# Attention scores computed transposed, with the mask and the row maxima added by matmuls, and ScalarE writing both copies of each relu

**Profile.** How to read it: one execution, slowest core, us unless ns; L and a number is a source line. 1 busy time by engine, 2 the same in 40 slices (tenths; PEclk the granted TensorE clock), 3 DMA queues, 4 the chain that set the end, 5 groups by cost and what they waited for, 6 DMA issues and landing times.

```text
span 679.5 us, 12226 instructions
## 1 busy us (share of the span) xinstructions
PE 620.1 (91%) x4204; PEld 548.9 (81%) x4204; DVE 553.7 (81%) x1162; ACT 244.0 (36%) x341; POOL 282.6 (42%) x224
## 2 busy tenths in 40 slices
PE   5976889979999989989999999989999999999993
PEld 3775679869879879869979879778888888898793
DVE  4888997997999999997999995976768668768770
ACT  2352332352243252252243242245245235334430
POOL 3364244235136225225136132123675647557471
PEclk9997789998989989997999999999999999999997
DMA  7698100000000000000000000155542551552410
GB/s 248 245 234 196 63 14 20 31 0 31 31 0 31 31 0 31 31 0 31 31 0 31 31 1 32 40 187 218 193 170 101 197 199 56 204 186 98 165 43 13
DMA packets 25782, 58.85 MB, mean 87 GB/s; under 512 B 4704, under 2 KB 16992, under 8 KB 22944
## 3 DMA queue, kind: packets, MB, share of 16 engines
q1 hardware_dynamic: 19568, 44.77, 19.7%
q0 software_dynamic: 4896, 12.87, 5.5%
q10 hardware_dynamic: 1296, 0.93, 0.5%
HBM read 40.27 MB, written 17.60 MB: 85 GB/s over the span
## 4 chain that ended last, share of the span: by engine, by line
PE 58%; DVE 22%; issue 15%; ACT 1%; DMA 1%; DVEq 0%; POOLq 0%; SPq 0%
PE ps L1103 27%; PE ps L1081 10%; DVE hh L733 7%; PE ps L1019 5%; PE ps L1041 4%; DVE SC L654 4%; PE ps L969 3%; DVE Zn L704 3%; DVE hl L735 2%; PE ps L989 2%; PE ps L1002 2%; PE ps L1059 1%; PE ps L950 1%; PE ps L1028 1%; PE ps L1117 1%
## 5 line engine op out<-in xcount | busy, mean ns | idle before, releaser
L488 ACT ACTIVATE hf<-ps,b_cur 128x512 f32<-128x512 f32 (+1 forms) x136 | 91.7, 675 | 180.4 <-PE ps L1081 123.1
L340 POOL TENSOR_TENSOR SC<-SC,mx 128x1024 f32<-128x1024 f32 x32 | 63.2, 1975 | 203.1 <-DVE mx L657 203.1
L735 DVE TENSOR_TENSOR hl<-hf,hh 128x512 fp32r<-128x512 f32 (+1 forms) x136 | 129.0, 949 | 4.7
L1103 PE MATMUL ps<-odd_w2h,hh 128*128 128x256 f32 x384 | 110.3, 287 | 6.1 <-DVE hl L735 6.1
L1103 PE MATMUL ps<-odd_w2h,hl 128*128 128x256 f32 x384 | 107.9, 281 | 0.0
L1103 PE MATMUL ps<-odd_w2l,hh 128*128 128x256 f32 x384 | 107.8, 281 | 0.0
L733 DVE CAST hh<-hf 128x512 fp32r<-128x512 f32 (+1 forms) x136 | 73.5, 541 | 29.9 <-ACT hf L488 29.8
L1103 PEld LDWEIGHTS ps<-odd_w2h,hh 128*128 128x128 f32 x384 | 72.5, 189 | 8.5 <-issue 4.5
L1019 PEld LDWEIGHTS ps<-vcur,PT 128*128 128x128 f32 x512 | 65.3, 204 | 15.6 <-issue 12.0
L1019 PE MATMUL ps<-vcur,PT 128*128 128x34 f32 x512 | 66.5, 288 | 8.7 <-DVE slot_i L722 8.6
L1103 PEld LDWEIGHTS ps<-odd_w2l,hh 128*128 128x128 f32 x384 | 72.5, 189 | 0.3
(11 more groups left out here) (179 smaller groups left out, 1332.1 us busy)
## 6 DMA issues: line engine op xcount, KB each, us to landing
stage<-in_L_ffn_w_dram SPq DMA_DIRECT2D x18, 1024.0 KB, 5.8
sorted_rows<-fill SPq DMA_DIRECT2D x1, 4626.0 KB, 26.1
shared_region<-sorted_rows SPq DMA_DIRECT2D x9, 514.0 KB, 6.2
X<-in_x_dram SPq DMA_DIRECT2D x8, 512.0 KB, 3.8
resid<-X SPq DMA_DIRECT2D x8, 512.0 KB, 2.6
X<-in_L_ffn_w_dram SPq DMA_DIRECT2D x1, 2048.0 KB, 19.0
stage<-in_L_ffn_sw_dram SPq DMA_DIRECT2D x2, 1024.0 KB, 6.1
crow_cur<-crow SPq DMA_DIRECT2D x9, 128.0 KB, 2.0
```

The costliest lines, as they stand in the source:

```text
L340: g.tensor_tensor(sc, sc, mx[:, i % 2, :].unsqueeze(2).broadcast_to([P, H, KEYS]), ALU.subtract).then_inc(s["p_sub"], 1)
L488: a.activation(hf[:, c % 2, 0:n], ps[:, up_bank(c, routed), 0:n], ACT.Relu, bias=b1_cur[:, c:c + 1]).then_inc(s["a_hf"], 1)
L735: v.tensor_tensor(hl[:, c, 0:n], hf[:, c % 2, 0:n], hh[:, c, 0:n].bitcast(F32), ALU.subtract).then_inc(s["v_hl"], 1)
L1103: last = T.matmul(banks[d % len(banks)][:, 0:C], hid[:, c, P * d:P * d + P], at[kind][:, c, :], start=(n == 0), stop=(n == 3 * HC - 1))
```

**Old kernel.**

| what | value |
|---|---|
| time, median of 3 runs | 681.64 us (677.95 to 684.22) |
| the profiled execution | 679.5 us span |
| busy: PE, DVE, ACT, POOL | 620.1, 553.7, 244.0, 282.6 us |
| one round of the batch loop: the slots of two batches are added up at 204.61 and 254.81 us | 50.2 us |
| first batch: the loop's first transposes on TensorE start at | 72.18 us |
| POOL `L340` (subtract maxima) | 32 x 1975 ns |
| ACT `L488` (relu) | 136 x 675 ns |
| DVE `L733`, `L735` (high, low copy of the relu) | 136 x 541 ns, 136 x 949 ns |

**Computes.**

```python
Q = layernorm(x) @ WQ + bQ;  K = ctx @ WK + bK;  V = ctx @ WV + bV
scores = einsum('bhqd,bhkd->bhqk', Qh, Kh) / sqrt(16)
scores = where(mask == 0, -1e9, scores)          # mask depends on (b, q, key)
attn = softmax(scores, axis=-1)
x = x + merge_heads(attn @ Vh) @ WO + bO
xf = layernorm(x)
top1 = argmax(softmax(xf @ gate_w.T))            # 2 experts
masked = xf[None] * one_hot(top1).T[:, :, None]
routing_output = sum_e relu(masked[e] @ w1[e] + b1[e]) @ w2[e] + b2[e]
shared = relu(xf @ sw1 + sb1) @ sw2 + sb2
x = x + routing_output + shared
```

**Patch.** The softmax's maxima are now taken from scores of the high parts alone (`scores`), made with queries on the partitions as before; a matmul of a 0/1 mask tile with a constant matrix adds -2^60 to the barred keys ahead of them in the same PSUM group. VectorE reduces these banks directly (`maxima`), and the negated maxima are laid out and transposed (`maxima_rows`, `maxima_T`). The scores proper are computed a second time with keys on the partitions (`scores_T`), in eight groups of two heads x 64 keys by 512 queries, each from a mask matmul, three matmuls on 32 rows and one on 8 rows that adds the maxima. ScalarE takes the exponential of each from PSUM into `PT`, and the values use that. GpSimd's subtraction, ScalarE's copy and the transposes of the probabilities are gone, and so is VectorE's minimum. ScalarE writes the relu twice, to `hf` and to `hh`, and VectorE makes the low copy only. The mask is loaded per batch, the first batch uses the split products, and the low parts of the shared weights are made later.

```diff
 (GpSimd)
-            def subtract_max(b, i):
-                pool.wait_ge(s["v_max"], b * 4 + i + 1)
-                sc = SC[:, i % 2, :].rearrange("p (h k) -> p h k", k=KEYS)
-                g.tensor_tensor(sc, sc, mx[:, i % 2, :].unsqueeze(2).broadcast_to([P, H, KEYS]),
-                                ALU.subtract).then_inc(s["p_sub"], 1)
...
-                subtract_max(b, 0)
-                subtract_max(b, 1)
...
-                subtract_max(b, 2)
-                subtract_max(b, 3)
...
             attention(0, True)
             keys_build(1, False)
-            shared_low("2", stage2)
+            shared_low("1", shared1)
+            shared_low("2", shared2)
+            values_of(1)
 (ScalarE)
+            def maxima_T(b):
+                act.wait_ge(s["t_mx"], b + 1)
+                a.activation(mT[:], Zb[0], ACT.Copy).then_inc(s["a_mT"], 1)
+            def expo(b, half):
+                for r in range(4 * half, 4 * half + 4):
+                    act.wait_ge(s["t_sT"], b * 8 + r + 1)
+                    a.activation(PT[:, r, :], ps[:, 2 + r % 4, :], ACT.Exp).then_inc(s["a_exp"], 1)
...
                 a.activation(hf[:, c % 2, 0:n], ps[:, up_bank(c, routed), 0:n], ACT.Relu, bias=b1_cur[:, c:c + 1]).then_inc(s["a_hf"], 1)
+                a.activation(hh[:, c, 0:n], ps[:, up_bank(c, routed), 0:n], ACT.Relu, bias=b1_cur[:, c:c + 1]).then_inc(s["a_hh"], 1)
 (VectorE)
-            def masked_max(b, i, first):
...
-                v.tensor_tensor(sc, Sb.rearrange("p s (h k) -> p (s h) k", k=KEYS),
-                                cap[:, bass.ds(b * TB + i, 1), :].broadcast_to([P, H, KEYS]), ALU.min).then_inc(s["v_min"], 1)
-                dve.wait_ge(s["v_min"], b * 4 + i + 1)
-                v.tensor_reduce(mx[:, i % 2, :], sc, AX.X, ALU.max).then_inc(s["v_max"], 1)
+            def barred_keys(b):
...
+                v.tensor_scalar(barred[:], barred_i[:], 0.0, None, ALU.is_equal).then_inc(s["v_bar"], 1)
+            def maxima(b, i):
+                dve.wait_ge(s["t_s"], b * 4 + i + 1)
+                v.tensor_reduce(mx[:, i, :], score_banks[i].rearrange("p s (h k) -> p (s h) k", k=KEYS),
+                                AX.X, ALU.max).then_inc(s["v_max"], 1)
+            def maxima_rows(b):
+                dve.wait_ge(s["v_max"], b * 4 + 4)
+                for st in range(2):
+                    last = v.tensor_scalar(mx_rows.rearrange("p i (t g q) -> p i t g q", t=2, g=2)[:, :, st, :, 0:HEADS8],
+                                           mx[:, :, HEADS8 * st:HEADS8 * st + HEADS8].unsqueeze(2).broadcast_to([P, TB, 2, HEADS8]),
+                                           -1.0, None, ALU.mult)
+                last.then_inc(s["v_mx"], 1)
-                v.tensor_copy(hh[:, c, 0:n], hf[:, c % 2, 0:n]).then_inc(s["v_hh"], 1)
-                dve.wait_ge(s["v_hh"], f * 8 + c + 1)
...
+                    ffn_in_low(f)
+                    maxima(b, 1)
+                    hidden_low(f, 0)
+                    maxima(b, 2)
+                    hidden_low(f, 1)
+                    gate(f, 0)
+                    maxima(b, 3)
+                    maxima_rows(b)
+                    hidden_low(f, 2)
...
 (TensorE)
+                for st in range(2):
+                    q = slice(64 * st, 64 * st + 64)
+                    T.matmul(banks[:, st, :], barred[q, P * i:P * i + P], bar[q, :, :].rearrange("p j n -> p (j n)"),
+                             start=True, stop=False, skip_group_check=True)
                 for k in range(KC):
                     for st in range(2):
                         q = slice(64 * st, 64 * st + 64)
-                            for n, (qq, kk) in enumerate(((qTh, kbh), (qTh, kbl), (qTl, kbh))):
-                                last = T.matmul(Sb[:, st, C * k:C * k + C], qq[q, k, P * i:P * i + P],
-                                                kk[q, k, :, :].rearrange("p j n -> p (j n)"), start=(n == 0), stop=(n == 2))
+                        last = T.matmul(banks[:, st, C * k:C * k + C], qTh[q, k, P * i:P * i + P],
+                                        kbh[q, k, :, :].rearrange("p j n -> p (j n)"), start=False, stop=(k == KC - 1),
+                                        skip_group_check=True)
-            def probs_T(b, i, first):
...
-                        last = T.transpose(A[hlf][:, P * j:P * j + P], SC[:, i % 2, P * q:P * q + P], ident[:])
+            def maxima_T(b):
+                pe.wait_ge(s["v_mx"], b + 1)
+                for i in range(TB):
+                    last = T.transpose(Zb[0][:, P * i:P * i + P], mx_rows[:, i, :], ident[:])
+                last.then_inc(s["t_mx"], 1)
+            def scores_T(b, half):
...
+                for g in range(4):
+                    q = slice(64 * (g % 2), 64 * (g % 2) + 64)
+                    T.matmul(ps[:, 2 + g, :], bar[q, 0:2, :].rearrange("p j n -> p (j n)"), barred[q, :],
+                             start=True, stop=False)
+                for kk, qq in ((kzh, qTh), (kzl, qTh), (kzh, qTl)):
+                    for g in range(4):
+                        q = slice(32 * g, 32 * g + 32)
+                        T.matmul(ps[:, 2 + g, :], kk[q, half, :, :].rearrange("p j n -> p (j n)"), qq[q, half, :],
+                                 start=False, stop=False)
+                pe.wait_ge(s["a_mT"], b + 1)
+                for g in range(4):
+                    q = slice(32 * g, 32 * g + HEADS8)
+                    T.matmul(ps[:, 2 + g, :], head_row[q, half, :, :].rearrange("p j n -> p (j n)"), mT[q, :],
+                             start=False, stop=True).then_inc(s["t_sT"], 1)
...
                 else:
                     shared_in_T(f)
-                scores(b, 1, first)
...
+                    scores(b, 1)
+                    pe.wait_ge(s["v_max"], b * 4 + 1)
                     up(f, 0)
+                    scores(b, 2)
                     up(f, 1)
+                    scores(b, 3)
                     up(f, 2)
-                probs_T(b, 0, first)
-                scores(b, 2, first)
...
+                    maxima_T(b)
                     up(f, 3)
+                    scores_T(b, 0)
...
                     up(f, 4)
                     up(f, 5)
+                    scores_T(b, 1)
+                    rank(f)
...
                     up(f, 6)
                     up(f, 7)
+                    for i in range(TB):
+                        values(b, i)
                     down(f, 0)
                     z_T(b)
```

More of the change, by code:

```diff
@@ L44, in attention_and_routed_ffn @@
     NOBODY = 1 << 20
-    MASKED = -1e9
+    BARRED = -2.0 ** 60
+    HEADS8 = H // 2
     EPS = 1e-5
@@ L107, in attention_and_routed_ffn @@
         hf = sb("hf", [P, 2, S])
+        with ExitStack() as first_life:
+            wk, wv, wq, wo = [first_life.enter_context(nc.sbuf_tensor(n, [P, KC, C], F32)) for n in ("wk", "wv", "wq", "wo")]
+            fill = first_life.enter_context(nc.sbuf_tensor("fill", [P, ROW], F32))
         hh = sb("hh", [P, HC, S], F32R)
+        with ExitStack() as first_life:
+            shared1 = first_life.enter_context(nc.sbuf_tensor("shared1", [P, KC, HID], F32))
+            shared2 = first_life.enter_context(nc.sbuf_tensor("shared2", [P, HC, C], F32))
         hl = sb("hl", [P, HC, S], F32R)
@@ new lines, in keys_build @@
+                pool.compute_val(b * 4 + 2)
+                pool.wait_ge(s["p_kb"], 2)
+                pool.wait_ge(s["p_kb"], b * 4 + 2)
+                g.tensor_tensor(kzl[:], kb.unsqueeze(2).broadcast_to([P, KC, 2, KEYS]), kzh[:, :, :, :].bitcast(F32),
+                                ALU.subtract).then_inc(s["p_kb"], 1)
+                pool.compute_val(b * 4 + 3)
+                pool.wait_ge(s["p_kb"], 3)
+                pool.wait_ge(s["p_kb"], b * 4 + 3)
+                g.tensor_tensor(kzl[:], kzl[:, :, :, :].bitcast(F32), two, ALU.mult).then_inc(s["p_kb"], 1)
@@ L343, in scatter, with values_of @@
+            def values_of(b, first=False):
+                if not first:
+                    pool.compute_val(b * 4)
+                    pool.wait_ge(s["t_z"], 4)
+                    pool.wait_ge(s["t_z"], b * 4)
+                g.tensor_copy(vcur[:], vblk[:, bass.ds(b, 1), :].rearrange("p b w -> p (b w)")).then_inc(s["p_vc"], 1)
             def scatter(f):
@@ L798, in attention @@
                     norm2(0, True)
-                    masked_max(1, 0, False)
+                    maxima(1, 0)
                 else:
-                    hidden_split(f, 7)
-                    normalise(b, 3)
+                    ffn_in_low(f)
[7 more added lines that the diff above has]
+                    hidden_low(f, 2)
+                    gate(f, 1)
+                    choose(f)
+                    hidden_low(f, 3)
+                    if not last:
+                        norm1_stats(b + 1)
+                    hidden_low(f, 4)
                     if not last:
                         norm1_root(b + 1)
+                    hidden_low(f, 5)
+                    slots(f)
```

(99 more changed lines are left out.)

393 lines of the change are left out of this document (166 added, 227 removed).

**Forecast.** The prediction took the batch loop as nearly TensorE-bound (busy 48.2 of 50 us). From 681.6 us it took 13 for the loop, 5 for the first batch and 3 for the routed stage: 660 us, range 642 to 680.

**After the run.** Change in run time: +6.0%.

The changed kernel takes 722.26 us (median of 4 runs, 721.50 to 722.84) against 682.93 us of the kernel before on the same chips: a ratio of 1.0602, 95% interval 1.0544 to 1.0660, so 6% slower. The profiled execution spans 721.0 us, 41.5 us more than the 679.5 us of before.

What follows compares the result with a forecast made beforehand.

Steps and rivals of the forecast that it cites:

- The net is about -1 us: TensorE per batch: 3.6 us of transposes and 1.5 of scores saved, 0.45 of transposes and 3.2 to 4.5 of matmuls added.
- The way named as strongest to end slower: Batch loop: 32-row matmuls do not overlap, adding 5 us a batch, about 695 us in all; chance of any slower result 0.12.
- VectorE freed by some 10 us a round: Batch loop: VectorE loses four minima of 1.2 us, eight casts and collisions with GpSimd, some 10 us.
- A stall of 3 us before the maxima: Batch loop: TensorE has three up steps of 1.40 us while VectorE does reductions, low copies and a gate; stall 3 us.
- Altogether a round takes about 48.3 us: Batch loop: a round takes about 48.3 us instead of 50.2, 13 us gained over seven rounds.
- The first batch loses its long serial steps ... some 5 us earlier: First batch: without its long serial steps it reaches the loop some 5 us earlier than 72 us.
- The routed stage gains 3 us: Routed stage: some 3 us gained, little because TensorE waits little and ScalarE needs 2 x 0.68 us beside 1.40 of matmuls.

**Why the prediction was wrong.**

The forecast was 660 us, 13 us gained in the batch loop, 5 in the first batch and 3 in the routed stage. The kernel took 722.3 us. In the profiled executions the loop lost 21.2 us, the first batch 19.3, and the rest 1.0.

**The main cause** is the order in which the changed kernel puts its work. It has three parts. The two that lie in the loop cost more than the loop lost, some 31 us against 21, since the work that the change takes away did give back about 10 us there: with all three orders mended the loop took 348.8 us, against 379.8 in the changed kernel and 358.7 in the kernel before.

- *The clock in the loop, about 18 us (what spreading the values gave back).* The values need all eight exponentials of a batch now, so their four tiles were put in one piece: 64 matmuls of 34 columns, about 7 us at full speed. Behind the second tile TensorE's granted clock falls from 1.0 to 0.54, that is to 1.2 of 2.4 GHz: the third and fourth tiles took 6.66 us instead of about 3.5, and the next down step 4.77 instead of 2.85, together 5 us a round. With the tiles spread between up and down steps, and the transposes of the next queries moved ahead of those of the attention's output, the kernel took 704.5 us. With the tiles left in one piece and only the short wait inside them removed, it took 721.6, and the clock fell to 0.55 with TensorE busy in all of 6.00 us. So here the one piece does it, not idleness. It is not the only thing that does: with the tiles spread alone, the clock was at 0.50 behind four of the seven waits of 2.7 us for VectorE, and with the tiles spread and the other two orders mended too, one round of seven had a clock of 0.50 to 0.66 all the same, and took 53.2 us.
- *The first batch, 19 us, of which 10 are shown.* ScalarE made the high parts of the output and the shared weights late, VectorE stood 8.6 us waiting for one of them, and GpSimd's two long subtractions (the low parts of the shared weights) of 4.5 us then fell on VectorE's reciprocal roots, where an instruction that takes 0.16 us alone took 4.36 and 4.50 us. The kernel before had two such collisions in the first batch too, but not right ahead of the loop: from the transposes of the next queries to the first round it took 16.1 us, the changed kernel 22.4. With the splits made earlier this was 15.9 us, the loop began at 81.5 us instead of 91.5, and the kernel took 712.6. The other 9 us against the 72.2 us of before were not tried, and their cause is not shown; the trace has there the first batch's values at a clock of 0.58 (12.17 us), and a wait of TensorE of 6.8 us while VectorE does the maxima and the value copies one behind the other.
- *The wait for the maxima, 13 us.* TensorE waited 2.7 us a round for VectorE, which had a gate to do first. With the gate moved behind the maxima the wait was 1.4 us and the kernel took 709.2.

With all three orders mended the kernel took 679.0 us, a ratio of 0.992 (0.988 to 0.997) to the kernel before. So even then the change gains under 1%, and not the 3% of the forecast.

Point by point:

- *"The net is about -1 us" of matmul work a batch, with 32-row matmuls overlapping at 3.2 to 4.5 us:* right in mechanism. The 40 matmuls of the transposed scores took 3.6 us; the twelve of one half 0.90 us, 75 ns each against 233 ns one after the other. A high-parts scores tile took 0.66 us, not 0.55, and the transposes of the maxima 0.66, not 0.45. The net by these rows is -3.64 - 1.04 + 0.66 + 3.6 = -0.4 us. The way named as strongest to end slower, that they would not overlap, did not happen; the kernel ended slower by another way. The Trainium skill (TensorE: Matmul & The Clock Gate, Measured speedup vs the span model) has 3.07 times for four row tiles of 512 columns; the trace agrees with 233 / 75 = 3.1.
- *VectorE freed by some 10 us a round:* right, from 47.1 to 33.3 us of 50. TensorE's idle time in a round of 50.2 us was 1.8 us, so only that much, and what the clock loses behind such waits, could come back. The cast and the second relu are a side matter: with the cast back on VectorE the kernel took 720.8 us.
- *A stall of 3 us before the maxima:* right, 2.7 us.
- *"Altogether a round takes about 48.3 us":* this step failed, twice. First, its own terms do not give 48.3: 50.2 less 1 of matmuls, less the 1.8 us that TensorE stood idle, plus a stall of 3 is 50.4, no gain at all. Second, it kept the lengths of a kernel in which sparse tiles of 1.7 to 1.95 us stand between dense steps, for a round in which they follow each other, and so put the loss by the clock at nothing; it was some 5 us a round. The changed kernel took 54.3 us on average. With all three orders mended, the rounds at full clock took 48.4 us. That this is near 48.3 is in part luck, since TensorE waited 1.4 us for the maxima there and not 3.
- *"The first batch loses its long serial steps ... some 5 us earlier":* this failed by 24 us: the loop began at 91.5 us. The prediction used the collision of VectorE with GpSimd as a gain in the loop and did not ask where the change put GpSimd's two longest instructions, nor which queue stands behind the late splits. These cost 10 us; the rest stays open.
- *The routed stage gains 3 us:* the stretch behind the loop lost 1. TensorE's waits for VectorE's low copies did shrink there, from 8.8 to 3.9 us, but its busy time rose by 2.6 us, and a wait of 2.2 us for a DMA was new.

The Trainium skill (TensorE: Matmul & The Clock Gate, What's actually happening) has a clock gate set by how busy TensorE has been. The trace agrees in part: the clock fell to 0.50 behind some waits of 2.7 us, but also with TensorE counted as busy in 6.00 of 6.00 us (0.55). The Trainium skill (GPSIMD Engine Reference, 1. Specifications) has GpSimd's way into SBUF shared with VectorE, for instructions with two SBUF inputs or in a two-port mode. The trace agrees: the held instruction, `rs * (rt + 1.5)`, has two inputs in SBUF and lasted 4.36 us beside one of 4.50.

**What to carry to other kernels.**

When work is regrouped, check what each engine will run in one piece, not only how much: a stretch of matmuls with few columns, priced from a kernel where it was broken up by dense ones, can run at half clock and take the dense step behind it along (here 5 us a round). Try it with the dense steps between, which gave back 18 us here, and look at the clock of the window rather than at the busy share. Work taken off another engine gives back at most the limiting engine's idle time and what the clock loses behind its waits: 92 us less on VectorE in the loop met 17.9 us of idle time on TensorE. One gate ahead of what the limiting engine waits for cost 1.4 us every round.

**What the runs showed of the hardware that was not expected.**

- The granted clock fell to 0.55 (1.2 GHz of 2.4) in a stretch with no idle time of TensorE, behind two tiles of 34-column matmuls that had run at 1.00 for 3.6 us, and stayed at 0.52 for most of the dense down step that followed, 5.13 us instead of 2.85.
- With the same tiles spread between dense steps (one, one, and then two together), the clock stayed at 1.00 over them in most rounds; behind the last pair, over transposes of 128 columns, it fell to 0.54 or 0.55 in some rounds. In one round of seven it fell behind the first piece, and was 0.50 over the second tile and the dense step, with TensorE busy throughout (3.26 and 5.27 us). What tells this round from the others is not known.
- Behind waits of TensorE of 2.1 to 2.7 us for VectorE the clock fell to 0.50 in some rounds and not in others: of the seven waits of 2.7 us for the maxima in the kernel with the tiles spread, four had the fall behind them and three had not.
- A VectorE instruction on four elements a partition was held for 4.4 and 4.5 us by one GpSimd instruction on two SBUF tiles, the full length of the latter, where its like takes 0.16 us. In the kernel before, one with a single tensor input was held in the same way, for 3.69 us. VectorE's low copies of the relu, with two SBUF inputs too, averaged 949 ns in the kernel before, with GpSimd's 32 subtractions, and 771 ns in the changed kernel, without them; the medians are the same (693 and 692 ns).
